# A penalty for absent edges by multiply-and-minimum on VectorE, kept for the second layer, and a chunk finish inside the next chunk

## What was changed

The exponential and the matmul with minus the identity go. In layer 0 VectorE replaces each quint of logarithms t by min(6e28 t, t), which for a negative t (no edge) is a huge negative number and for others t itself; the quint is stored back into the count matrix, and layer 1 loads it and adds it as it is, with neither logarithm nor minimum. A buffer is reloaded only when its store is done. The sums of a chunk and the spread denominators are copied out by ScalarE, the reciprocal is made by VectorE in two halves at tiles 11 and 13 of the next chunk, the product by GpSimd, and the projection by TensorE after tile 16, in a bank of the score slots that the tiles from 19 on leave free by swapping slots.

```diff
 LEAD = 3
+PART = 16
+PP = PART + LEAD
+INVERT = 11
...
+STEEP = 6e28
...
         score_slot = [PS[0:P, 2 * r:2 * r + 2, 0:D] for r in range(2)]
+        part_bank = 2 * (PP % 2)
+        def slot_of(i):
+            return (i + (i >= PP)) % 2
...
                     sp.wait_ge(sem("y_ready"), 5)
+                if CBUFS <= k < CH * QUINTS + CBUFS:
+                    sp.wait_ge(sem("gaps_stored"), 32 * (k - CBUFS + 1))
...
                     sp.dma_start(C5[k % CBUFS][q], cnt_rows[q, g * QN:(g + 1) * QN, c * D:(c + 1) * D]).then_inc(sem(f"count_loaded{k % CBUFS}"), 16)
+            def store(k):
+                c, g = k // QUINTS, k % QUINTS
+                sp.wait_ge(sem("steepened"), k + 1)
+                for q in (slice(0, SPLIT), slice(SPLIT, P)):
+                    sp.dma_start(cnt_rows[q, g * QN:(g + 1) * QN, c * D:(c + 1) * D], C5[k % CBUFS][q]).then_inc(sem("gaps_stored"), 16)
...
                 load(k)
+                if CBUFS - 1 <= k < CH * QUINTS + CBUFS - 1:
+                    store(k - CBUFS + 1)
...
             for l in range(2):
+                def normalize(c):
+                    pool.wait_ge(sem("sums_out"), 2 * (l * CH + c + 1))
+                    pool.wait_ge(sem("sums_inverted"), 2 * (l * CH + c + 1))
+                    nc.gpsimd.tensor_tensor(AOn, AOn, DN, ALU.mult).then_inc(sem("normalized"), 1)
...
                             nc.gpsimd.tensor_tensor(t, t, MB, ALU.subtract).then_inc(sem("shifted"), 1)
+                        if c and i == INVERT + 3:
+                            normalize(c - 1)
+                normalize(CH - 1)
...
                 nc.scalar.activation(C5[k % CBUFS], C5[k % CBUFS], ACT.Ln, scale=2.0).then_inc(sem("logged"), 1)
-                act.wait_ge(sem("logged"), k + 1)
-                if k >= 2:
-                    act.wait_ge(sem("scores_in_psum"), QN * (k - 1))
-                nc.scalar.activation(G5[k % 2], C5[k % CBUFS], ACT.Exp, scale=-GAP_SCALE, bias=BC[0:P, 17:18]).then_inc(sem("gaps_ready"), 1)
...
                     act.wait_ge(sem("weighted_sums"), l * ATT + (c + 1) * NT)
+                    act.wait_ge(sem("projected"), l * CH + c)
                     nc.scalar.activation(DN, DEN, ACT.Identity, bias=BC[:, 18:19]).then_inc(sem("sums_out"), 1)
+                    nc.scalar.activation(AOn, AO, ACT.Copy).then_inc(sem("sums_out"), 1)
+                def copy_spread(c):
+                    act.wait_ge(sem("sums_spread"), l * CH + c + 1)
+                    nc.scalar.activation(DN, DEN, ACT.Copy).then_inc(sem("spread_copied"), 1)
...
                     act.wait_ge(sem("projected"), l * CH + c + 1)
-                    nc.scalar.activation(h_(1, c * D, D), PS[F:128, 4, 0:D], ACT.Identity, bias=BC[F:128, 16:17]).then_inc(sem("attended"), 1)
+                    nc.scalar.activation(h_(1, c * D, D), PS[F:128, part_bank, 0:D], ACT.Identity, bias=BC[F:128, 16:17]).then_inc(sem("attended"), 1)
...
                             exps(c - 1, i)
-                        if l == 0 and c >= 2 and i == 0:
+                        if l == 0 and c >= 2 and i == PART + 2:
...
                         k = QUINTS * (l * CH + c) + i // QN + 2
-                        if c < CH and i % QN == 2 and k < 2 * CH * QUINTS:
+                        if c < CH and i % QN == 2 and i < NT - QN and k < CH * QUINTS:
...
                         spread(c)
+                    if c:
+                        copy_spread(c - 1)
+                    k = QUINTS * (l * CH + c) + QUINTS + 1
+                    if c < CH and k < CH * QUINTS:
+                        logs(k)
...
+                def steepen(k):
+                    dve.wait_ge(sem("logged"), k + 1)
+                    nc.vector.scalar_tensor_tensor(C5[k % CBUFS], C5[k % CBUFS], STEEP, C5[k % CBUFS], ALU.mult, ALU.min).then_inc(sem("steepened"), 1)
...
                     k = n // QN
-                    dve.wait_ge(sem("logged"), k + 1)
+                    if l == 0:
+                        dve.wait_ge(sem("steepened"), k + 1)
+                    else:
+                        dve.wait_ge(sem(f"count_loaded{k % CBUFS}"), 32 * (k // CBUFS + 1))
...
                     dve.wait_ge(sem("scores_in_psum"), n + 1)
-                    nc.vector.tensor_tensor(Ts[:, n % SLOTS], score_slot[n % 2],
+                    nc.vector.tensor_tensor(Ts[:, n % SLOTS], score_slot[slot_of(i)],
...
                     nc.vector.tensor_tensor(t, t, MB, ALU.subtract).then_inc(sem("shifted_by_vector"), 1)
-                def normalize(c):
...
-                    dve.wait_ge(sem("sums_spread"), l * CH + c + 1)
-                    link(nc.vector.reciprocal(rec, DEN))
-                    nc.vector.tensor_tensor(AOn, AO, rec, ALU.mult).then_inc(sem("normalized"), 1)
+                def invert(c, part):
+                    dve.wait_ge(sem("spread_copied"), l * CH + c + 1)
+                    q = DN[:, part * D // 2:(part + 1) * D // 2]
+                    nc.vector.reciprocal(q, q).then_inc(sem("sums_inverted"), 1)
...
                     dve.wait_ge(sem("projected"), l * CH + c + 1)
-                    nc.vector.tensor_tensor(O[:, BLK * c:BLK * c + BLK, :], PS[0:MW, 4, 0:BLK * F].rearrange("p (t f) -> p t f", t=BLK),
+                    nc.vector.tensor_tensor(O[:, BLK * c:BLK * c + BLK, :], PS[0:MW, part_bank, 0:BLK * F].rearrange("p (t f) -> p t f", t=BLK),
                                             BR[0:MW, 256:320].unsqueeze(1).to_broadcast([MW, BLK, F]), ALU.add).then_inc(sem("attended"), 1)
+                if l == 0:
+                    steepen(0)
                 for c in range(CH + 1):
-                    if c >= 2:
-                        normalize(c - 2)
                     for i in range(NT):
-                        if c >= 2 and i == LEAD and l:
+                        k = QUINTS * c + i // QN
+                        if l == 0 and i % QN == 0 and 0 < k < CH * QUINTS:
+                            steepen(k)
+                        if c >= 2 and i in (INVERT, INVERT + 2):
+                            invert(c - 2, (i - INVERT) // 2)
+                        if c >= 2 and i == PP and l:
...
                             shift(c - 1, i)
-                normalize(CH - 1)
+                for part in range(2):
+                    invert(CH - 1, part)
...
                     if n >= 2:
-                        pe.wait_ge(sem("scored"), n - 1)
-                    if i % QN == 0:
-                        pe.wait_ge(sem("gaps_ready"), n // QN + 1)
-                    for h in range(HEADS):
-                        nc.tensor.matmul(score_slot[n % 2][:, h, :], minus[0:P, 0:P], G5[n // QN % 2][:, i % QN, :], start=True, stop=False)
+                        pe.wait_ge(sem("scored"), n if i == PP else n - 2 if i == PP + 1 else n - 1)
+                    if c >= 2 and i == PP + 1:
+                        pe.wait_ge(sem("attended"), l * CH + c - 1)
...
                         q = slice(F * h, F * h + F)
-                        ins = nc.tensor.matmul(score_slot[n % 2][:, h, :], kT[q, i * P:(i + 1) * P], qT[q, c * D:(c + 1) * D], start=False, stop=True)
+                        ins = nc.tensor.matmul(score_slot[slot_of(i)][:, h, :], kT[q, i * P:(i + 1) * P], qT[q, c * D:(c + 1) * D], start=True, stop=True)
...
                     pe.wait_ge(sem("weighed"), n + 1)
-                    if i == 0 and c:
-                        pe.wait_ge(sem("attended"), l * CH + c)
+                    if i == 0 and l * CH + c:
+                        pe.wait_ge(sem("sums_out"), 2 * (l * CH + c))
...
                         return
+                    if i == 1 and l * CH + c:
+                        pe.wait_ge(sem("spread_copied"), l * CH + c)
...
                 def spread_sums(c):
-                    pe.wait_ge(sem("sums_out"), l * CH + c + 1)
+                    pe.wait_ge(sem("sums_out"), 2 * (l * CH + c) + 1)
...
                     pe.wait_ge(sem("normalized"), l * CH + c + 1)
+                    pe.wait_ge(sem("scored"), l * ATT + min(ATT, (c + 2) * NT + PP - 1))
...
                     if l == 0:
-                        nc.tensor.matmul(PS[F:128, 4, 0:D], halves, AOn, start=True, stop=False)
-                        nc.tensor.matmul(PS[F:128, 4, 0:D], ws_(0), h_(0, c * D, D), start=False, stop=True).then_inc(sem("projected"), 1)
+                        nc.tensor.matmul(PS[F:128, part_bank, 0:D], halves, AOn, start=True, stop=False)
+                        nc.tensor.matmul(PS[F:128, part_bank, 0:D], ws_(0), h_(0, c * D, D), start=False, stop=True).then_inc(sem("projected"), 1)
...
                     for q in range(BLK):
-                        to, a = PS[0:MW, 4, q * F:(q + 1) * F], c * D + q * MW
+                        to, a = PS[0:MW, part_bank, q * F:(q + 1) * F], c * D + q * MW
...
                             scores(c, i)
-                    if c >= 2:
-                        project(c - 2)
...
                             weighted(c - 1, i)
+                        if c >= 2 and i == PART:
```

(22 more changed lines are left out.)

## The program it belongs to

```python
q = (x @ wq + bq).reshape(n, H, C); k = (x @ wk + bk).reshape(n, H, C); v = (x @ wv + bv).reshape(n, H, C)
alpha = jnp.einsum('ehc,ehc->eh', q[dst], k[src]) / jnp.sqrt(C)
amax = segment_max(alpha, dst); ex = jnp.exp(alpha - amax[dst])
denom = segment_sum(ex, dst); a = ex / (denom[dst] + 1e-16)
out = segment_sum(a[:, :, None] * v[src], dst).mean(axis=1)
return out + x @ ws + bs
```

## Baseline

| what | value |
|---|---|
| time, median of 3 runs (lowest, highest) | 3996.8 us (3995.5, 4016.3) |
| the profiled execution: own time, span | 3999.3 us, 3997.5 us |
| PE, DVE, ACT, POOL busy | 81%, 66%, 21%, 69% of the span |
| PE from 2700 us to 3280 us (attention) | 525.0 us busy of 580, granted clock 0.95 |
| DVE in the same stretch | 395.9 us busy |
| L1069 matmul x700, L561 Exp x70 | 211.1 us, 151.4 us busy |
| L853 (350 scores), L865 (308 maxima) | 1084 ns, 1089 ns each |
| L885 reciprocal x14, L886 product x14 | 2957 ns, 624 ns each |
| DMA share in the same stretch | 0.26, 67 GB/s |

### Its profile

How to read it: one execution, slowest core, us unless ns; L and a number is a source line. 1 busy time by engine, 2 the same in 40 slices (tenths; PEclk the granted TensorE clock), 3 DMA queues, 4 the chain that set the end, 5 groups by cost and what they waited for, 6 DMA issues and landing times.

```text
span 3997.5 us, 58129 instructions
## 1 busy us (share of the span) xinstructions
PE 3247.6 (81%) x19359; PEld 1774.8 (44%) x19359; DVE 2618.8 (66%) x8573; ACT 844.6 (21%) x931; POOL 2745.9 (69%) x1903
## 2 busy tenths in 40 slices
PE   4778877777787777788777778768999998999996
PEld 3555555555555555555555555532222223322222
DVE  5666666666666666666666666657666676666666
ACT  2000000000000000000000000054544552444452
POOL 3588888888888888888888888735556650666652
PEclk7899888889988888998888899889999997999998
DMA  8411111111111111111111111123222212222220
GB/s 310 137 13 13 13 13 13 12 13 13 13 13 13 13 12 13 13 13 13 13 13 12 13 13 13 9 36 88 68 68 57 68 46 53 60 65 60 68 57 8
DMA packets 221373, 155.27 MB, mean 39 GB/s; under 512 B 145285, under 2 KB 202091, under 8 KB 221291
## 3 DMA queue, kind: packets, MB, share of 16 engines
q0 software_dynamic: 137984, 26.19, 11.4%
q1 hardware_dynamic: 63145, 120.71, 10.5%
q10 hardware_dynamic: 20162, 7.27, 0.9%
HBM read 112.79 MB, written 41.22 MB: 39 GB/s over the span
## 4 chain that ended last, share of the span: by engine, by line
DMA 26%; PE 26%; POOL 18%; issue 17%; DVE 5%; ACT 4%; SPq 2%; POOLq 0%; DVEq 0%; ACTq 0%
DMA edge_counts<-small 25%; POOL nodes_and_gaps L381 10%; POOL edge_counts L390 8%; PE PS L1072 7%; PE PS L1095 7%; PE PS L1102 4%; PE PS L1069 4%; ACT nodes_and_gaps L561 2%; SPq L324 2%; DVE scores L880 1%; DVE dense_weights L885 1%; ACT scores L582 1%; PE PS L1050 1%; DVE scores L853 1%; PE PS L1084 1%
## 5 line engine op out<-in xcount | busy, mean ns | idle before, releaser
L986 PE MATMUL PS<-scores 128*128 128x320 bf16 x11760 | 1847.0, 322 | 531.4 <-DVE scores L727 531.4
L986 PEld LDWEIGHTS PS<-scores 128*128 128x128 bf16 x11760 | 1226.4, 105 | 1164.0 <-DVE scores L727 540.6
L390 POOL DMA_INDIRECT edge_counts<-small x752 | 1211.3, 1611 | 266.1 <-issue 266.1
L424 POOL TENSOR_TENSOR scores<-scores,max_of_targets 125x896 f32<-125x896 f32 x320 | 680.1, 2167 | 608.5 <-ACT max_of_targets L577 608.5
L381 POOL DMA_INDIRECT nodes_and_gaps<-xj_rows,small x784 | 797.9, 1018 | 289.2 <-issue 131.4
L688 DVE SCALAR_TENSOR_TENSOR scores<-PS,small,scores 128x256 bf16<-128x256 f32 x784 | 332.7, 480 | 673.0 <-PE PS L966 673.0
L727 DVE TENSOR_SCALAR scores<-scores,small 128x192 bf16<-128x192 bf16 x3920 | 745.8, 297 | 3.5
L853 DVE TENSOR_TENSOR scores<-PS,counts_and_logs 125x896 f32<-125x896 f32 x350 | 378.7, 1084 | 305.0 <-PE PS L1102 263.0
L1095 PE MATMUL PS<-scores,v_nodes 125*64 125x448 f32 x1400 | 348.1, 581 | 56.0 <-ACT scores L582 47.6
L1072 PE MATMUL PS<-q_features,k_features 64*125 64x448 f32 x1400 | 370.0, 606 | 0.0
L865 DVE TENSOR_TENSOR PS<-PS,scores 125x896 f32<-125x896 f32 x308 | 335.3, 1089 | 0.0
(11 more groups left out here) (164 smaller groups left out, 1940.7 us busy)
## 6 DMA issues: line engine op xcount, KB each, us to landing
counts_and_logs<-edge_counts SPq DMA_DIRECT2D x70, 980.0 KB
edge_counts<-counts_and_logs SPq DMA_DIRECT2D x50, 766.0 KB
nodes_and_gaps<-xj_rows,small POOLq DMA_INDIRECT x784
edge_counts<-small POOLq DMA_INDIRECT x752
counts_and_logs<-edge_counts SPq DMA_DIRECT2D x70, 113.8 KB
scores<-in_edge_attr_dram ACTq DMA_DIRECT2D x95, 48.0 KB
scores<-in_edge_attr_dram ACTq DMA_DIRECT2D x95, 16.0 KB
out_dram<-nodes_and_gaps SPq DMA_DIRECT2D x1, 756.0 KB
```

Of the source, the lines that this page charges most:

```text
L390: pool.indirect_dma_start(cnt_dram, bass.IndirectOffsetOnAxis(ap=index[:, s:s + 1], axis=0), value[:, s:s + 1], None, compute_op=ALU.add). ...
L424: nc.gpsimd.tensor_tensor(t, t, MB, ALU.subtract).then_inc(sem("shifted"), 1)
L986: ins = nc.tensor.matmul(PS[:, b, 0:HI * F], onehot[:, s, b * P:b * P + 128], spread[:, s, i].rearrange("p h f -> p (h f)"), start=first a ...
```

## On the chip

The edit saved 2.8% of the run time.

The changed kernel takes 3889.0 us (3882.9 to 3894.3) against 3998.4 us of the kernel before on the same chip: a ratio of 0.972, interval 0.9699 to 0.9742, so 109 us less. The profiled execution spans 3892.5 us.

What follows compares the result with a forecast made beforehand. TensorE was taken to set the pace in layer 1, VectorE in layer 0. Layer 1 gains 6 x (13 + 3) = 96 us, layer 0 -4, the end -2: 3997 - 90, about 3907; predicted 3905 us, range 3850 to 3950.

Steps and rivals of the forecast that it cites:

- TensorE's pace in layer 1: Layer 1's middle chunks: two tiles take 4.60 us instead of 5.64, TensorE still sets the pace, saving 13 us a chunk.
- The finish: Chunk boundary: the first weighted product comes earlier; of 6 us, some come back in mid chunk, leaving about 3 us.
- Its other step: Chunk boundary: the first weighted product starts about 3.5 us after GpSimd's first shift, instead of 10.2 us.
- Layer 0 gains nothing: Layer 0's middle chunks: minima cost 23 us, VectorE needs 81 us plus its boundary wait, eating TensorE's 13 us.
- How VectorE and GpSimd disturb each other: Layer 0: one minimum costs 2.5 us with GpSimd idle, up to 5.2 us beside its shifts.
- Chunk 0: Layer 0's first chunk: no TensorE time to win, so it pays about 10 us.
- Stores off the path: Layer 0's stores, like ScalarE's exponential of 2240 elements, are off the path.
- The way to slower: Layer 0: minimum and shifts block each other, loads wait for stores; 5 us more per quint, near 4120 us; chance 0.04.

## Looking back

### Why the prediction was right, and which of its terms were off

The change made the kernel 109 us faster (3998.4 to 3889.0 us); forecast were 3905 us and a range of 3850 to 3950, which held the time. The main cause of the gain: in layer 1 TensorE no longer multiplies by minus the identity and nothing takes that work's place, which with the finish moved in both kernels is 13 us in each middle chunk (80.7 to 68.0 us). The rest is the finish of a chunk, which no longer stands ahead of the next one's products, and with it TensorE's waits and the lower clock behind them. Layer 1's six middle chunks fell from 522.2 to 406.2 us. In layer 0 the same gain was eaten by the minimum on VectorE: 509.4 us before, 510.4 us after. The sum came out within 16 us partly by luck: layer 1 gave 20 us more than its term, and layer 0 with its chunk 0 lost 10 us where 4 were forecast.

- **TensorE's pace in layer 1: right.** Two tiles without the subtraction were forecast at 4.60 us, 5.64 us before; the trace shows 4.60 us. With the finish moved in both kernels, the new penalty took a middle chunk of layer 1 (mean of the last five) from 80.7 to 68.0 us: the 13 us of the forecast. VectorE has more room there than was forecast: its additions and maxima last 1.09 us each but start 1.00 us apart, so two tiles need 4.0 us of it, not 4.36.
- **The finish: right in kind, too small, and its clock was left out.** It was put at 3 us a chunk. Moved alone, it took such a chunk of layer 1 from 88.4 to 80.7 us, 8 us; on top of the new penalty it was worth 5 us (73.1 to 68.0). That makes layer 1's gain 116 us where 96 were forecast, the largest miss of the sum. The forecast had only waits in this term. In the kernel before, TensorE waited about 2 us at a time around the finish, and behind such a wait four matmuls took 1.86 us instead of 1.02, at a granted clock of 0.51 from 3579 to 3589 us; with the finish moved alone the clock of the chunks was 1.00 instead of 0.92 to 0.94. TensorE's busy time for the same matmuls fell by 6.0 of the 7.7 us (82.2 to 76.1 us a chunk), and by 2.7 of the 5.1 us on top of the penalty (66.7 to 64.0 us). What is left, 1.7 and 2.4 us, is the waits, near the 3 us of the forecast. Its other step held: the first weighted product came 3.1 us behind GpSimd's first shift, 3.5 forecast, 10.2 before. What the projection costs in mid chunk no run shows by itself.
- **Layer 0 gains nothing: right, and the reason only in part.** The minimum was put at 2.5 us alone and up to 5.2 us beside GpSimd, 23 us a chunk. Measured: 2.48 us alone, 3.8 us in the mean of the middle chunks, 19 us a chunk. With a reduction over 8 columns in its place, which has one operand in SBUF and leaves the penalty out, layer 0's six middle chunks take 407.6 us, 103 us less than in the changed kernel, and the kernel takes 3778.0 us. But the forecast let VectorE set the pace, with 81 us of work in a chunk; it was busy 73.9 of 85.1 us, and both it and TensorE (69.5 us) waited in turn. TensorE's waits again cost clock: 0.91 in these chunks, and 417.1 us of busy time for matmuls that took 381.8 us at 0.99 in the kernel with the short reduction. How much of those 35 us lies on the path isn't shown.
- **How VectorE and GpSimd disturb each other: only half seen.** The forecast took contention as a slower rate, twice the time for twice the data. It is a wait. A minimum over 8 columns, 0.16 us of work, took 16.47 us and ended when GpSimd's run of 25 shifts did; a full one took 8.57 us, of which 6.2 us lay before the end of GpSimd's run. Of the changed kernel's 35 minima two waited 6 us, the others 2 us or less. A reduction of the same 2240 elements, with one operand in SBUF and five columns of output, took 2.47 to 2.49 us each time, and with it the kernel took 3834.3 us. The Trainium skill has this in "SBUF — State Buffer", section "Who interferes with whom": a VectorE instruction with two SBUF inputs contends with a GpSimd instruction that reads SBUF, through an exclusive lock, and one with a single SBUF input outside the two-port modes does not. By that rule, both halves agree with the trace here. The same page of the Trainium skill says, in "Summary: rules for kernel authors", that the second one to issue blocks until the first finishes. The 16.47 us cover about eight shifts of 2.08 us, so here the wait lasted over many instructions, and the measurement decides.
- **Chunk 0: right.** About 10 us were forecast, 9.4 us were measured: VectorE sets the pace there, and four minima of 2.48 us stand between its additions, 9.9 us, with nothing to pay for them. With the short reduction in their place the same stretch took 80.8 us instead of 90.9.
- **Stores off the path: neither confirmed nor refuted.** Without the 35 stores the kernel took 3877.5 us, a ratio of 0.9716 (0.9681 to 0.975) to the kernel before, where the changed kernel has 0.972. Layer 0's six middle chunks were 10 us shorter, with a mean minimum of 3.4 us instead of 3.8. With the stores in place and the short reduction, layer 0's middle chunks take no longer than layer 1's (407.6 and 407.8 us), so by themselves they hold nothing up.
- **The way to slower** was minima and shifts that block each other all through layer 0, with 5 us more a quint. The blocking exists, but waits of 6 us were two in 35, and the mean minimum of the middle chunks was 1.4 us above its length, not 5.

The two parts of the change add up in the total, 60 us for the new penalty alone and 51 us for the moved finish alone, but not in layer 1: its middle chunks lost 92 and 39 us by the parts alone, and 116 us by both.

### What to carry to other kernels

Work taken from the engine that sets the pace is worth its time only where the engine that takes it over has room in each small period. Here the same edit was worth 13 us a chunk in the layer where VectorE got nothing for it. Where VectorE got one more operation every five tiles, a reduction of 2.5 us that never waited left 57 us of the gain in six chunks (509.4 to 452.4 us), and the minimum, which waits beside GpSimd, left none. More score slots between TensorE and VectorE might soften this; no run tried it. Before an operation is placed on VectorE beside a busy GpSimd, count its operands in SBUF: with two it may wait for a pause of GpSimd whatever its size (0.16 us of work took 16.47 us), and an operand in PSUM, or a form with one operand, is worth looking for. When an experiment shortens an operation and gains only half, look at the durations one by one before blaming another engine. And when a change removes waits of TensorE, compare its busy time for the same matmuls too: in the moved finish that was 6.0 of 7.7 us, more than the waits themselves.

### What the runs showed of the hardware

The wait is not bounded by the size of the operation: min, median and max of the 8-column minimum were 0.16, 1.56 and 16.47 us. It works both ways: GpSimd's shift took 2.43 us in the mean of layer 0's middle chunks with the minimum in place, against 2.09 us in the kernel before. GpSimd's back-to-back shifts were not interrupted during the two longest waits (12.35 us for 6, 52.11 us for 25, 2.06 and 2.08 us each), while most of the other short minima beside GpSimd's shifts ended after 1.3 to 2.1 us. What decides between the two isn't shown. The additions and maxima with one operand in PSUM, 1.08 and 1.09 us, were the same beside GpSimd and without it. One operation shows both cases in every kernel here, the kernel before too: the first maximum of a chunk reads two score tiles in SBUF, the later ones one there and one in PSUM, over the same 896 elements. From the changed kernel (durations min/median/max, in ns):

```profile
L902 DVE TENSOR_TENSOR PS<-PS,scores x308: 1083/1090/1092, 2695.3 to 3813.7; 125x896 f32<-125x896 f32 x154
L902 DVE TENSOR_TENSOR PS<-scores x14: 1090/2984/3005, 2693.3 to 3758.6; 125x896 f32<-125x896 f32 x14
```

The 1.09 us are from chunk 0, where GpSimd is idle; the 3.0 us are beside its shifts.

TensorE's granted clock fell behind its waits: to 0.51 after waits of about 2 us at a chunk's start in the kernel before, to 0.53 after 7.3 us behind the longest minimum. With the finish moved alone, TensorE waited 1.8 us at a chunk's end and 1.4 us at the next one's start, and the clock stayed at 1.00 in layer 1; so the length of one wait doesn't settle it, and what does isn't shown.
